# Third expert stage: gamma and beta folded into the first layer's weights and bias

## The edit

The affine part of the normalisation leaves the tokens. POOL multiplies gamma into the first expert layer's weights in place (1,024 columns on 128 partitions). PE multiplies the weights, as they are before that, by beta, in eight matmuls of one column, ACT copies the eight columns to SBUF, and POOL adds them to the bias that ACT uses in the GELU. The number of idle matmuls stays as it was: 7 become 4 ahead of the eight matmuls and 3 behind them. DVE writes `XN` in one instruction instead of two. Some pairs of semaphores are merged into one (`q_mid` and `q_low` into `q_act`, for instance), with the same waits; the parts of the diff that only do this are left out here.

```diff
...
+        B12, B12M = sb("b1_2_folded", [P, E]), sb("b1_2_beta", [P, E])
...
+            pool.wait_ge(S["fold2_in"], 1)
+            pool.tensor_tensor(B12[:, :], B12M[:, :], w("b1_2"), ALU.add).then_inc(S["folded2"], 1)
+            pool.wait_ge(S["folded2"], 1)
+            pool.tensor_scalar(w("w1_2"), w("w1_2"), w("gam2"), None, ALU.mult).then_inc(S["folded2"], 1)
             gates32(2)
...
             pe.wait_ge(S["topped"], QT * HEADS)
-            idle(7, MB)
+            idle(4, MB)
+            pe.wait_ge(S["v2_ready"], 4)
+            for ch in range(E):
+                last = mm(PS[:, G, ch:ch + 1], w("w1_2", 64)[:, ch * P:(ch + 1) * P], w("bet2", 64), start=True, stop=True)
+            last.then_inc(S["fold2_mm"], 1)
+            idle(3, MB)
             pe.wait_ge(S["top_sum"], 1)
             idle(7, MB)
...
             pe.wait_ge(S["xn"], 2)
+            pe.wait_ge(S["folded2"], 2)
             ffn(2, XN)
...
                     act.activation(HR[:, at % RING, :, :], two(ZA if ch % 2 == 0 else ZB), func,
-                                   bias=w(f"b1_{n}")[:, ch:ch + 1]).then_inc(S["act_out"], 1)
+                                   bias=(B12 if n == 2 else w(f"b1_{n}"))[:, ch:ch + 1]).then_inc(S["act_out"], 1)
...
                 act.activation(SE[:, a:b, :, 0:keys], SE[:, a:b, :, 0:keys], ACT.Exp).then_inc(S["exp2_out"], 1)
+            act.wait_ge(S["fold2_mm"], 1)
+            act.activation(B12M[:, :], PS[:, G, 0:E], ACT.Copy).then_inc(S["fold2_in"], 1)
             table(ACT.Sqrt)
...
             act.wait_ge(S["w_r2"], 16)
+            act.wait_ge(S["folded2"], 1)
             hidden(2, ACT.Gelu, range(1))
...
             dve.wait_ge(S["bc"], 6)
-            link(dve.tensor_tensor(XN[:, :], XC[:, :], psBC2, ALU.mult))
-            dve.tensor_scalar(XN[:, :], XN[:, :], w("gam2"), w("bet2"), ALU.mult, ALU.add).then_inc(S["xn"], 1)
+            dve.tensor_tensor(XN[:, :], XC[:, :], psBC2, ALU.mult).then_inc(S["xn"], 1)
             router(2, None)
...
```

More of the change, by code:

```diff
@@ L97 @@
 lru_u lru_w
-k_done q_done v2_done q_hi q_rest q_mid q_low q_parts k_parts k_bcast v2_ready score_mm score_red late_keys late_keys_in top_in top_out top_sum sub2 exp2_out norm2
+k_done q_done v2_done q_hi q_rest q_act q_parts k_parts k_bcast v2_ready score_mm score_red late_keys late_keys_in top_in top_out top_sum sub2 exp2_out norm2
 prob2 prob2_t prob2_copied ctx2_done ctx2_ready
-x3_done x3_ready s3_done h3_t h3_copied exp3_in exp3_out p3_ready p3_t p3_copied0 p3_copied1
-h3_ready y3_done comb3_done wd_c logits3_T logits3_in bias3 bias3_c bias3_split hres hres_in tile3 ss
+x3_done s3_done h3_t third_in exp3_in exp3_out p3_ready p3_t p3_copied0 p3_copied1
+fold2_mm fold2_in folded2
+h3_ready y3_done comb3_done wd_c logits3_T bias3 bias3_c bias3_split hres turned3_in tile3 ss
 out_act out_dve stored""".split()
@@ L829, in _ @@
             idle(6, ZA + 1)
-            pe.wait_ge(S["q_low"], 1)
+            pe.wait_ge(S["q_act"], 2)
             pe.wait_ge(S["q_parts"], 1)
@@ L919, in _ @@
             residual("ident")
-            pe.wait_ge(S["x3_ready"], 1)
+            pe.wait_ge(S["third_in"], 1)
             for h in range(2):
@@ L928, in _ @@
             idle(10, ZB)
-            pe.wait_ge(S["h3_copied"], 1)
+            pe.wait_ge(S["third_in"], 2)
             for h in range(2):
@@ L994, in _ @@
             part(0, 0)
-            pe.wait_ge(S["logits3_in"], 1)
+            pe.wait_ge(S["turned3_in"], 1)
             mm(PS[:, G + 1, E:FT * E].rearrange("p (g e) -> p g e", e=E), LT[:, 0:P],
@@ L1130, in _ @@
             act.wait_ge(S["q_rest"], 1)
-            act.activation(q2b[:, :], qres[0:64, :], ACT.Copy).then_inc(S["q_mid"], 1)
-            act.activation(QA[64:128, :], qres[64:128, :], ACT.Copy).then_inc(S["q_low"], 1)
+            act.activation(q2b[:, :], qres[0:64, :], ACT.Copy).then_inc(S["q_act"], 1)
+            act.activation(QA[64:128, :], qres[64:128, :], ACT.Copy).then_inc(S["q_act"], 1)
             act.wait_ge(S["v2_done"], 1)
@@ L1169, in _ @@
             act.wait_ge(S["x3_done"], 1)
-            act.activation(XT[:, :], PS[:, ZB, 0:HALF], ACT.Copy).then_inc(S["x3_ready"], 1)
+            act.activation(XT[:, :], PS[:, ZB, 0:HALF], ACT.Copy).then_inc(S["third_in"], 1)
             act.wait_ge(S["h3_t"], 1)
             act.activation(HB[:, :, :].rearrange("p b d -> p (b d)"), flat2(G, PER * P, POS), ACT.Copy)\
-               .then_inc(S["h3_copied"], 1)
+               .then_inc(S["third_in"], 1)
             for h in range(2):
@@ L1192, in _ @@
             act.wait_ge(S["logits3_T"], 1)
-            act.activation(LT[:, :], PS[:, MB, 0:P + 64], ACT.Copy).then_inc(S["logits3_in"], 1)
+            act.activation(LT[:, :], PS[:, MB, 0:P + 64], ACT.Copy).then_inc(S["turned3_in"], 1)
             table(ACT.Exp)
@@ L1197, in _ @@
             act.wait_ge(S["hres"], 1)
-            act.activation(YM[0:64, 0, :, E], PS[0:64, YB, 0:D], ACT.Copy).then_inc(S["hres_in"], 1)
+            act.activation(YM[0:64, 0, :, E], PS[0:64, YB, 0:D], ACT.Copy).then_inc(S["turned3_in"], 1)
             act.activation(YM[:, 1:FT, :, E].rearrange("p (h b) d -> p h b d", b=2),
                            PS[:, YB, D:D + 2 * P].rearrange("p (b h d) -> p h b d", b=2, h=2), ACT.Copy)\
-               .then_inc(S["hres_in"], 1)
+               .then_inc(S["turned3_in"], 1)
             table(ACT.Sqrt)
@@ L1543, in _ @@
             dve.tensor_tensor(slots(qres), psQ, slots(QA), ALU.subtract).then_inc(S["q_rest"], 1)
-            dve.wait_ge(S["q_mid"], 1)
+            dve.wait_ge(S["q_act"], 1)
             dve.tensor_tensor(QB[0:64, 0:QT * P], qres[0:64, :], q2b[:, :], ALU.subtract).then_inc(S["q_parts"], 1)
@@ L1670, in summed3 @@
                 p = rows3(q)
-                dve.wait_ge(S["hres_in"], 1 if q == 0 else 2)
+                dve.wait_ge(S["turned3_in"], 2 if q == 0 else 3)
                 sync()
```

## The computation

```python
def _L2_ffn_ref(x, gamma, beta, Wr, br, W1, b1, W2, b2):
    ...
    xn = (x - mu) * jax.lax.rsqrt(var + EPS) * gamma + beta
    logits = jnp.einsum('bsd,de->bse', xn, Wr) + br
    top_vals, top_idx = jax.lax.top_k(logits, K)
    ...
    for e in range(E):
        h = jax.nn.gelu(jnp.einsum('bsd,dh->bsh', xn, W1[e]) + b1[e], approximate=False)
        y_e = jnp.einsum('bsh,hd->bsd', h, W2[e]) + b2[e]
        y = y + y_e * w_full[..., e, None]
    return y
```

## Where the time went without the edit

| | before |
|---|---|
| median of 3 runs | 147.52 us (147.13 to 147.79) |
| profiled execution: its own time, its span | 147.68 us, 145.9 us |
| PE, PEld busy | 132.4 us (91%), 72.9 us (50%) |
| DVE, ACT, POOL busy | 95.1 us (65%), 66.1 us (45%), 44.3 us (30%) |
| chain that ended last, by engine | PE 69%, DVE 23%, ACT 4%, issue 3% |
| idle matmuls of PE (L474) | 123, 34.1 us |

### One profiled run, no edit

How to read it: one execution, slowest core, us unless ns; L and a number is a source line. 1 busy time by engine, 2 the same in 40 slices (tenths; PEclk the granted TensorE clock), 3 DMA queues, 4 the chain that set the end, 5 groups by cost and what they waited for, 6 DMA issues and landing times.

```text
span 145.9 us, 2995 instructions
## 1 busy us (share of the span) xinstructions
PE 132.4 (91%) x1159; PEld 72.9 (50%) x1159; DVE 95.1 (65%) x301; ACT 66.1 (45%) x142; POOL 44.3 (30%) x99
## 2 busy tenths in 40 slices
PE   6999999989998996899999869998999999999960
PEld 2444566647963542554553324663454465554640
DVE  6506757799953386666778999629467477306991
ACT  3555780377601101691443006365860555568352
POOL 8819887579740000036000034000592000000000
PEclk9999999999999999999999999999999999999999
DMA  4999992000000000000020000000000000000001
GB/s 158 346 401 354 244 355 119 0 4 0 4 0 0 0 4 0 0 2 0 9 56 0 0 2 4 0 0 4 0 0 0 0 4 0 0 4 0 2 0 41
DMA packets 3830, 7.74 MB, mean 53 GB/s; under 512 B 1596, under 2 KB 1820, under 8 KB 3816
## 3 DMA queue, kind: packets, MB, share of 16 engines
q1 hardware_dynamic: 3504, 7.44, 15.5%
q10 hardware_dynamic: 312, 0.11, 0.3%
HBM read 7.18 MB, written 0.15 MB: 50 GB/s over the span
## 4 chain that ended last, share of the span: by engine, by line
PE 69%; DVE 23%; ACT 4%; issue 3%; DVEq 0%; ACTq 0%
PE ps L474 12%; PE ps L534 5%; PE ps L521 4%; PE ps L481 4%; PE ps L489 4%; DVE scores L1552 3%; PE ps L648 3%; DVE residual L1673 3%; PE ps L528 2%; DVE patch_sb L1665 2%; PE ps L503 2%; PE ps L693 2%; PE ps L701 2%; PE ps L605 2%; PE ps L637 2%
## 5 line engine op out<-in xcount | busy, mean ns | idle before, releaser
L474 PE MATMUL ps<-idle_operand 128*128 128x512 bf16 x123 | 34.1, 393 | 3.2 <-DVE scores L1552 1.6
L1037 ACT ACT_TABLE_LOAD x16 | 20.5, 1283 | 0.3
L474 PEld LDWEIGHTS ps<-idle_operand 128*128 128x128 bf16 x123 | 10.4, 102 | 16.9 <-issue 3.7
L1025 ACT ACTIVATE squares<-ps 128x288 f32<-128x288 f32 x7 | 2.9, 411 | 23.8 <-PE ps L792 8.4
L381 POOL CAST combine_parts_T<-combine_parts_T 64x288 f32<-64x288 bf16 x2 | 0.8, 418 | 36.7 <-DVE combine_parts_T L1287 36.7
L1259 DVE COPY centred<-ps 128x288 f32<-128x288 f32 x7 | 3.2, 456 | 11.9 <-ACT squares L1025 11.9
L1339 DVE TENSOR_TENSOR hidden_gated<-hidden,ps 128x576 f32<-128x576 f32 x12 | 8.4, 750 | 3.3 <-PE ps L528 3.3
L976 PE MATMUL ps<-weights_sb,hidden 128*128 128x256 f32 (+2 forms) x28 | 9.8, 472 | 0.0
L1045 ACT ACTIVATE hidden<-ps,weights_sb 128x576 f32<-128x576 f32 x12 | 8.5, 738 | 2.5 <-PE ps L521 2.1
L1552 DVE TENSOR_REDUCE scores<-ps 128x32 f32<-128x512 f32 (+1 forms) x13 | 7.7, 653 | 0.7 <-PE ps L844 0.7
L446 POOL TENSOR_TENSOR patch_sb<-scores,top 128x288 f32<-128x288 f32 (+1 forms) x2 | 1.6, 782 | 18.2 <-DVE top L1561 18.1
(11 more groups left out here) (346 smaller groups left out, 281.1 us busy)
## 6 DMA issues: line engine op xcount, KB each, us to landing
patch_sb<-patches SPq DMA_DIRECT2D x6, 288.0 KB, 4.8
weights_sb<-weights SPq DMA_DIRECT2D x1, 717.0 KB, 14.0
weights_sb<-weights SPq DMA_DIRECT2D x1, 689.0 KB, 12.7
weights_sb<-weights SPq DMA_DIRECT2D x1, 640.0 KB, 6.8
weights_sb<-weights SPq DMA_DIRECT2D x1, 532.0 KB, 7.5
weights_sb<-weights SPq DMA_DIRECT2D x1, 512.0 KB, 10.3
weights_sb<-weights SPq DMA_DIRECT2D x1, 394.0 KB, 11.3
selectors<-sels SPq DMA_DIRECT2D x1, 384.0 KB, 9.8
```

Of the source, the lines that this page charges most:

```text
L474: mm(PS[:, bank, :], idle_in[:, 0:P], idle_in[:, :], start=True, stop=True)
L1037: act.activation(warm[:, tables[0]:tables[0] + 1], warm[:, 0:1], func)
```

## Expected

PE and DVE were taken to set the pace by turns where the change acts; +0.5 us before the transposes less 0.15 us before the expert matmuls, slightly less for overlap, gave 147.75 us, range 147.15 to 148.35.

## Timing with the edit

Run time went up by 0.95%.

The kernel became slower by about 1%: 148.64 us (148.23 to 149.01) against 147.47 us before, ratio 1.0095 with a 95% interval of 1.0074 to 1.0116, which is about 1.4 us.

The account below looks back on a forecast made before the run.

Parts of the forecast that it names:

- The cost of the eight matmuls: On PE during DVE's top-8 search: eight fp32 one-column matmuls, each loading 128 columns, take about 1.0 us.
- The slack of PE: On PE from about 90.1 to 90.63, before the transposes: about 0.5 us, hiding that much of the new matmuls.
- overlap of the small matmuls with the idle ones: On PE ahead of the transposes: some overlap leaves a little less than +0.35 us, so 147.75 us.
- The way to a slower kernel: Each new matmul costs 0.155 us like an expert matmul, nothing returns at 99.09: +0.75 us, 148.3 us; slower 0.16.
- The removed DVE instruction: DVE's 0.43 us at 98.61, before the expert matmuls: only about 0.15 us comes back, as two idle matmuls hold PE.
- The other additions: ScalarE's copy and table load and GpSimd's multiply: several us until their results are wanted, so nothing counted.
- The sum: Whole kernel: +0.5 us at the transposes less 0.15 us at the expert matmuls, +0.35 us at most.

## Looking back

### Why the prediction was wrong

The main cause: the eight matmuls of weights by beta are sixteen passes of PE, which cost 1.87 us on the chain. They stand in DVE's top-8 search, where PE fills its waits with idle matmuls, and the slack that was left hid only 0.36 us of them, so that the transposes of the probabilities start 7.08 us behind DVE's first top-8 instruction instead of 5.57 us, 1.51 us later. With these matmuls alone added to the kernel before, it took 148.66 us, ratio 1.0094; the whole change has 1.0095; the change without them has 0.9986 (0.9964 to 1.0007), no longer slower.

- **The cost of the eight matmuls was put at 1.0 us; it is 1.87 us. This is the step that failed.** The price of a pass was right: 0.11 to 0.13 us was read from neighbouring rows, and it measured 1.87 / 16 = 0.117 us. The number of passes was wrong. A row of the profile counts records, one for each pass, and these fp32 matmuls of the program have two each: eight matmuls are x16. That could be read before: `variance` issues three matmuls, one for each of three strips of tokens, and its row says x6. The prediction took the transposes as its pattern, which are ten in the program and x10 in their row, with one pass each. All passes of the kernel after's new line, by the view of one source line (minimum, median and maximum in ns), are alike:

```profile
L876 PEld LDWEIGHTS ps<-weights_sb x16: 183/188/188, 87.0 to 88.7; 64*128 64x128 f32 x16
L876 PE MATMUL ps<-weights_sb x16: 247/247/267, 87.0 to 88.7; 64*128 64x1 f32 x16
```

  These durations overlap, so the pitch from one pass to the next is what counts. The Trainium skill, page "TensorE: Matmul & The Clock Gate", section "LDWEIGHTS (loading the stationary operand)", gives a load as its columns divided by 1.2, in ns, whatever the rows: 107 ns for 128 columns. The pitch in the trace is near that, 117 ns for a pass with 64 rows and 128 columns of weights and a single streamed column, although a load's own record lasts 183 to 188 ns.
- **The slack of PE was put at about 0.5 us; 0.36 us of the cost was hidden** (1.87 - 1.51). The prediction itself noted that an idle matmul takes some 0.2 us of this slack, and then subtracted the 0.5 us whole. This is a smaller error of the same sum.
- **A last 0.12 us was taken off for an overlap of the small matmuls with the idle ones** (147.52 + 0.35 = 147.87 us became 147.75 us). No row gave that amount. In the chain after, the small matmuls take their full 1.87 us between 1.04 us of idle ones ahead of them and 2.48 us behind.
- **The way to a slower kernel was named with the same mistake.** The prediction saw 148.3 us if each new matmul cost as much as an expert matmul. It put that at 0.155 us, which is one pass of two: x8 in the row are four matmuls of the program.
- **The removed DVE instruction was to give back 0.15 of its 0.43 us; it gave 0.06 us.** The mechanism was right: two idle matmuls stand on PE between the broadcasts and the expert matmuls, and in the kernel after they hold the expert matmuls until 99.61, 0.45 us after the normalised tokens (`XN`) are there. From the first of the two to the expert matmuls it is 0.53 us instead of 0.60 us. With the new matmuls in place of seven idle ones, taking out these two as well started the expert matmuls 0.40 us earlier.
- **The other additions cost nothing, as predicted.** GpSimd's multiplication and ScalarE's copy were there in the kernel without the eight matmuls, which ran as fast as before within the interval (ratio 0.9986). The table load of ScalarE stayed early there, 3.33 us behind the start of the top-8 search. In the change with seven idle matmuls fewer it came at 5.00 us, as late as in the whole change (4.99 us), and that kernel was no slower than before either (ratio 0.9982).
- **The sum.** +1.51 us at the transposes, less 0.05 us within them (the second follows the first after 0.11 us, and before after 0.16 us; why stays open), less 0.06 us for `XN`, is +1.40 us; the trace has +1.42 us to the end, and the timing +0.95% of 147.5 us = 1.40 us. The forecast of 147.75 us, with a range up to 148.35 us, was too low.

What made 1.87 us of work cost time in a stretch where PE only waits for DVE is that its waiting is filled with a fixed number of idle matmuls, 22 before and after. With seven of them taken out, the same eight matmuls cost nothing (ratio 0.9982, 0.9955 to 1.0008).

### What to carry to other kernels

An engine whose waits are filled with idle work by count has only the slack that this filler leaves, so new work there has to replace filler of the same duration, and an instruction saved on another engine comes back only when the filler in front of the consumer goes too. Before a small fp32 matmul is priced from a row, compare the row's count with the number of matmuls in the program: here each was two passes, and a pass with 128 weight columns took 0.117 us even for a single streamed column.

### What the hardware showed beside

GpSimd's instructions stretched beside DVE's probabilities, which read two inputs in SBUF, and DVE's did not. In the kernel after, adding eight columns took GpSimd 0.92 us beside DVE's probabilities (89.25 to 90.10), and the long multiplication came behind them:

```profile
89.24 0.92 POOL L460 TENSOR_TENSOR b_folded<-b_beta,weights_sb 128x8 f32<-128x8 f32 x1 [0.35 <-ACT b_beta L1161]
...
90.26 2.85 POOL L462 TENSOR_SCALAR weights_sb<-weights_sb 128x1024 f32<-128x1024 f32 x1
```

In the change without the eight matmuls the order was the other way round: the same addition was over before DVE began, and took 0.20 us, and the multiplication ran beside the probabilities and took 3.60 instead of 2.85 us. That is 0.75 us more, nearly the 0.85 us of DVE's two instructions, which took 0.85 us in every one of these kernels, also before, where GpSimd had nothing to do beside them. The multiplication began 0.10 us ahead of DVE's instructions there, and DVE still did not wait. The Trainium skill, page "Advanced Engine Details and Errata", section "GPSIMD Details", says that GpSimd shares a read and a write interface with DVE, and conflicts with DVE instructions that have two SBUF inputs; beside the probabilities the trace agrees, with the whole delay on GpSimd's side. Not every overlap shows it: in the change with seven idle matmuls fewer, the last 0.35 us of the multiplication ran beside another DVE instruction with two SBUF inputs (`bias_rows`), and it took 2.84 us. The delay cost the kernel after nothing, since GpSimd was done 6.5 us before its weights were used.
